# Decoder layer with mixture of experts on one core: read-backs a tile sooner, GpSimd's additions moved within the tile, bias copies moved to the tile's end

## What was changed

Three edits. `Y_AFTER` puts each piece's read-back behind the load of one tile earlier. GpSimd's `add_second(k)` moves from behind the four scatters of tile 26+k to between the third and the fourth scatter of tile 25+k, the same tile in which VectorE makes `add_first(k)`; it waits for that. VectorE's `bias` copy of tile i+2 comes at the end of tile i, right behind the copies `vh`, `number` and `weight` and ahead of `add_first`, where it stood between `gl` and `wl` of tile i+1.

```diff
-Y_AFTER = {27: 0, 28: 1, 30: 2, 32: 3, 34: 4, 36: 5, 38: 6}
+Y_AFTER = {26: 0, 27: 1, 29: 2, 31: 3, 33: 4, 35: 5, 37: 6}
@@ gpsimd, the loop over tiles
                             sent = k + 1
-                    if 0 <= i - SUM_FROM - 1 < len(HALVES):
-                        add_second(i - SUM_FROM - 1)
+                            if k % TQ == TQ - 2 and 0 <= i - SUM_FROM < len(HALVES):
+                                add_second(i - SUM_FROM)
@@ vector
-                def split_w(i):
+                def copy_bias(i):
 
                     dve.wait_ge(w_in[i % NW].sem, w_in[i % NW].val(i // NW))
                     if i >= NY:
                         dve.wait_ge(yT_ok.sem, yT_ok.val(i - NY))
                     nc.vector.tensor_copy(bias[i % NY][:], wraw[i % NW][:, F + FC * D:F + FC * D + FC + 1]).then_inc(bias_ok.sem, 1)
+
+                def split_w(i):
+
+                    if i <= LATE + 1:
+                        copy_bias(i)
                     dve.wait_ge(wh_ok.sem, wh_ok.val(i))
@@ vector, tile()
                     if behind is not None:
                         split_v(behind)
                         read_slots(behind)
+                        if LATE <= i and i + 2 < NT:
+                            copy_bias(i + 2)
```

## The computation

```python
comb = jnp.sum(jax.nn.one_hot(top_i, E, dtype=x.dtype) * gate_probs[..., None], axis=-2)   # top 2 of E = 8
h  = gelu(einsum('bsd,edf->ebsf', x, W1) + b1[:, None, None, :])     # F = 512
eo = einsum('ebsf,efd->ebsd', h, W2) + b2[:, None, None, :]
x  = x + einsum('ebsd,bse->bsd', eo, comb)                           # out, 8192 x 128
```

## Baseline

| what | value |
|---|---|
| time, median of 3 runs (lowest to highest) | 1106.95 us (1094.07 to 1107.13) |
| time of the profiled execution | 1100.43 us |
| its span | 1098.5 us |
| busy PE / DVE / ACT / POOL | 84% / 73% / 72% / 59% |
| PE / DVE / ACT / POOL busy in 1010 to 1020 us | 9.64 / 9.97 / 8.38 / 8.50 us of 10 |
| granted TensorE clock in 970 to 980, 1010 to 1020 and 1030 to 1040 us | 0.75, 1.00, 0.66 |

### Profiler output for the unedited kernel

How to read it: one execution, slowest core, us unless ns; L and a number is a source line. 1 busy time by engine, 2 the same in 40 slices (tenths; PEclk the granted TensorE clock), 3 DMA queues, 4 the chain that set the end, 5 groups by cost and what they waited for, 6 DMA issues and landing times.

```text
span 1098.5 us, 30473 instructions
## 1 busy us (share of the span) xinstructions
PE 922.6 (84%) x11109; PEld 668.7 (61%) x11109; DVE 800.3 (73%) x2203; ACT 796.1 (72%) x1652; POOL 651.7 (59%) x836
## 2 busy tenths in 40 slices
PE   2576778899988989898998889878788999989891
PEld 1344456666656656666666666656566778867661
DVE  2553666777787787787787777576559988889893
ACT  2154467878877877787888767777778799978681
POOL 2353333456676676576576564556457677767675
PEclk9995989999999999999999999999899999989896
DMA  4628877757767766667776761743325577766553
GB/s 101 133 60 148 152 132 142 160 106 159 160 125 155 155 132 154 145 130 152 152 131 148 158 124 51 174 86 97 92 63 145 161 250 233 215 217 211 184 185 105
DMA packets 108140, 158.82 MB, mean 145 GB/s; under 512 B 16829, under 2 KB 82000, under 8 KB 103384
## 3 DMA queue, kind: packets, MB, share of 16 engines
q1 hardware_dynamic: 95640, 137.07, 54.7%
q0 software_dynamic: 9168, 17.21, 5.3%
q10 hardware_dynamic: 3184, 2.60, 0.8%
HBM read 103.12 MB, written 53.78 MB: 143 GB/s over the span
## 4 chain that ended last, share of the span: by engine, by line
PE 44%; DVE 22%; issue 9%; ACT 8%; DMA 7%; POOL 7%; ACTq 1%; SPq 1%; DVEq 0%; POOLq 0%
PE pv L1804 8%; PE sc_m L1779 6%; PE wb L1756 5%; PE wb L1762 5%; PE wb L1751 4%; PE sc_a L1790 3%; DVE gl L1395 3%; DVE negm_m L1180 3%; DVE on L1194 2%; DVE negm_cm L1180 2%; PE pv L2040 2%; DMA cbig<-parts_m 2%; ACT probs L929 2%; DMA ya<-y_d 2%; PE pv L2033 1%
## 5 line engine op out<-in xcount | busy, mean ns | idle before, releaser
L929 ACT ACTIVATE probs<-sc_a 77x512 f32<-77x512 f32 (+1 forms) x512 | 302.1, 597 | 94.8 <-PE sc_a L1790 90.5
L698 POOL DMA_INDIRECT y_d<-yo,row x156 | 169.5, 1086 | 83.8 <-issue 44.0
L1180 DVE TENSOR_REDUCE negm_m<-sc_m 128x4 f32<-128x512 f32 x256 | 170.8, 683 | 44.5 <-PE sc_m L1779 41.6
L689 POOL DMA_INDIRECT xs_d<-xrow,slot_i x128 | 135.7, 1060 | 105.9 <-PE sc_a L1790 65.7
L1804 PE MATMUL pv<-probs,big 128*32 128x128 f32 x4096 | 170.5, 286 | 2.3 <-issue 2.1
L1180 DVE TENSOR_REDUCE negm_cm<-sc_m 128x4 f32<-128x308 f32 x256 | 116.2, 470 | 76.9 <-PE sc_m L1779 75.5
L1395 DVE TENSOR_TENSOR gl<-g,gh 128x512 fp32r<-128x512 f32 x156 | 109.2, 708 | 27.2 <-ACT g L1078 27.1
L1779 PE MATMUL sc_m<-qkbig 48*128 48x128 bf16 x1024 | 105.0, 233 | 24.7 <-DVE negm_m L1180 14.8
L1804 PEld LDWEIGHTS pv<-probs,big 128*32 128x32 f32 x4096 | 99.5, 111 | 39.1 <-ACT probs L929 14.1
L1779 PEld LDWEIGHTS sc_m<-qkbig 48*128 48x128 bf16 x1024 | 61.6, 100 | 92.3 <-DVE negm_m L1180 48.2
L1790 PE MATMUL sc_a<-qkbig 51*128 51x128 bf16 x1024 | 102.9, 227 | 7.6 <-ACT probs L929 7.4
(11 more groups left out here) (240 smaller groups left out, 2338.8 us busy)
## 6 DMA issues: line engine op xcount, KB each, us to landing
wraw<-W_dram SPq DMA_DIRECT2D x39, 516.0 KB, 4.5
xg<-xs_d SPq DMA_DIRECT2D x39, 260.0 KB, 2.7
ya<-y_d SPq DMA_DIRECT2D x14, 512.0 KB
stk_q<-parts_q SPq DMA_DIRECT2D x16, 384.0 KB, 2.5
stk_k<-parts_k SPq DMA_DIRECT2D x16, 384.0 KB, 2.7
qkbig<-stk_q SPq DMA_DIRECT2D x32, 192.0 KB
qkbig<-stk_k SPq DMA_DIRECT2D x32, 192.0 KB
stk_cq<-parts_cq SPq DMA_DIRECT2D x16, 384.0 KB, 2.7
```

The source lines that it names most:

```text
L689: nc.gpsimd.indirect_dma_start(out=xs_d, in_=xrow[b % 2][:, c // 2, c % 2, :], in_offset=None, out_offset=bass.IndirectOffsetOnAxis(ap=slo ...
L698: nc.gpsimd.indirect_dma_start(out=y12_d, in_=yo[i % NY][:, c, :], in_offset=None, bounds_check=2 * B * S - 1, oob_is_err=False, out_offse ...
L929: nc.scalar.activation(probs[e % 4][0:rows], sc_a[e % 2][0:rows], ACT.Exp, scale=scale)\
L1180: nc.vector.tensor_reduce(out=negm[n][:, s, HG * g + 4 * half:HG * g + 4 * half + 4], in_=sc_m[u % 2][:, 0:4 * cols].rearrange("p (j k) -> ...
```

## A guess before measuring

GpSimd's round of 7.03 us was taken to bound the tiles with additions: 14 us less, 18 with cheaper scatters, 16 taken with the tail unchanged. From 1106.95 us that gave 1091, stated as 1090 us, 8 in 10 between 1080 and 1099.

## Timing with the edit

New time over old: 0.9866, so faster.

The kernel after takes 1088.97 us (median of 20 runs, 1081.94 to 1097.19) against 1106.47 us before (20 runs beside them, 1093.80 to 1113.83): ratio 0.9866, 95% interval 0.9835 to 0.9897. The ratio compares fast runs alone, leaving out those over 1.5% above the fastest of their kernel, and is not the quotient of the two medians, which would be 0.984, or 17.5 us. The profiled execution took 1089.81 us, its span 1087.7 us.

What follows compares the result with a forecast made beforehand.

Steps and rivals of the forecast that it cites:

- the waits: VectorE's two waits for the read-back, 5.9 us together, 2.9 us of it ahead of the first addition, would be covered.
- the held copy: `vh` on VectorE, 1.88 us beside GpSimd's 1.32 us addition against 0.46 us in tiles without additions, would be freed.
- the floor that its sum was built on: In tiles with additions, GpSimd's four scatters and an addition take 7.03 us without a pause, limiting the gain.
- VectorE sets the pace, and part of it is not work: Tiles 25 to 38, about the last 130 us: VectorE sets the pace, its copy `vh` held 1.88 us by GpSimd's addition.
- The copy no longer waits, since the addition falls on two-operand work: GpSimd's addition goes behind the tile's copies, where VectorE has only two-operand work for some 4 us.
- A read-back a tile sooner covers both waits: Both waits of about 3 us go; the piece that must see tile 28's last scatter gains less.
- GpSimd won't keep up; its round takes 7.03 us: The loop's 22 us, and 2.9 more, are not all gained: GpSimd's four scatters and addition take 7.03 us.
- The last scatter: End of GpSimd's chain: twelve rounds to 1055.8, an addition and 13 scatters to 1073.7 us, against 1087.9 before.
- the forecast 14: 14 us less to the end of GpSimd's scatters with rounds of 7.03 us; 18 with rounds of 6.7 us.
- It would have ended slower: Fourth scatter, held behind VectorE's sum, delays `written`, read-backs and loads some 1 us a tile: 1115 us; slower given 0.02.

## Afterwards

### Why the prediction was right

The time was: 1090 us was forecast, within 2% and faster, and 1088.97 us was measured. Its reasons held in part: the waits and the held copy were right, the floor that its sum was built on, GpSimd's round, was not, and that the sum came out so near owes something to luck.

The main cause of the gain is that the sums read back from DRAM arrive before VectorE needs them. With the earlier read-backs as the only edit, the stretch from VectorE's first addition to the end, with the wait ahead of it, fell from 127.8 to 118.3 us, 9.5 of the 13.7 us of the whole change, and the kernel measured 0.993 of before. The waits themselves were 5.9 us. About 3.0 us are slower tiles behind them: the second interval between additions behind each wait was 9.38 and 9.42 us, where 7.66 is the pace. The last 0.6 us lie in the tail. TensorE's granted clock was 0.75 of full speed in 970 to 980 and 0.66 in 1030 to 1040 us before, and 1.00 in both after (the third figure from the end of each line, by stretches of 10 us):

```profile
970.00:980.00 10.00, 9.99 (x51) 7.97 (x49) 9.47 (x20) 9.54 (x17) 5.65 (x4) 1.00 0.81 269
1030.00:1040.00 10.00, 9.84 (x48) 7.50 (x46) 9.97 (x20) 9.24 (x18) 8.59 (x8) 1.00 0.64 210
```

The clock's part in the slower tiles was not measured by itself. With the bias copies as the only edit the second stop was a wait of 1.77 us instead of 2.98, the clock in 1030 to 1040 us stayed at 1.00, and the second interval behind it was 8.91 us with another wait of 1.20 in it, so 7.7 us without.

The second cause is 4.2 us of the stretch, and two edits make it together, GpSimd's addition moved and the bias copy moved: the tiles with additions went from 7.66 to 7.10 us each, 92.0 to 85.7 us over twelve, and the tail gave 2.1 of the 6.3 us back. Neither edit does it alone. GpSimd's move alone measured 0.998 of before, the bias copies' move alone 0.9998; with the bias copy put back where it was in the changed kernel a tile took 7.69 us and the kernel 1091.92, with GpSimd's addition put back 7.61 to 7.66 us and 1094.23. This part rests on the traces: those two kernels, at ratios of 0.9898 (0.9831 to 0.9966) and 0.9913 (0.9877 to 0.9949), are not told from the changed one (0.9835 to 0.9897) by the times.

Point by point:

- "VectorE sets the pace, and part of it is not work": right. `vh`, a copy that GpSimd's addition had held, fell from 1.88 to 0.43 us.
- "The copy no longer waits, since the addition falls on two-operand work": right for the copies, but those instructions are held as well. In the trace after, the two `gl` (VectorE subtractions, both inputs in SBUF) behind `xl` take 2.13 us from start to start instead of 1.20. The hold shrank from 1.47 to 0.93 us a tile, it did not vanish.
- The bias copy was given no part of its own. It has one: left where it was, between `gl` and `wl`, it is what the addition meets, and its 128x5 elements then take 1.70 us.
- "A read-back a tile sooner covers both waits": right. For the piece that must see tile 28's last scatter the gain is less, as said: its load was issued at 1010.79 us and its read-back only at 1015.50, but its addition at 1022.87 did not wait.
- "GpSimd won't keep up; its round takes 7.03 us": the number was near (7.10 measured), the reason was not. This is the step that failed. 0.40 us less work for VectorE made a tile 0.40 us shorter, to 6.70, with all of GpSimd's work in place, so GpSimd's round was no floor at 7.03. That round itself holds lengthened scatters, of 1.26 and 1.50 us where 0.97 is the least; with all at the least it would be about 6.6 us (four starts of 1.28 and one of 1.47, an estimate), and a floor there was not ruled out. And with two memsets in place of the addition, 1.0 us of GpSimd's time in place of 1.3 and nothing read, a tile took 6.56 us on average. The round is common to both engines: VectorE's 6.17 us of work and a hold. More work for GpSimd does lengthen it: a memset of 0.54 us made a tile 0.48 or 0.73 us longer, by where it stood.
- The last scatter was forecast to end at 1073.7 us, 14 sooner than the 1087.9 read from the profile before. That reading was of the last but one; the last runs from 1088.18 to 1089.15 us. In the changed kernel it runs from 1078.35 to 1079.32, 9.8 us sooner and 5.6 later than forecast: 2.9 us since the first addition started at 973.58 in this execution, not at about 970.7; 2.1 since GpSimd took 86.5 us from its first to its 13th addition, not 84.4, that first addition alone being 2.86 us long; and 0.5 in the 13 scatters at the end. Since an execution's start shifts by as much, the 13.7 us of the stretch are the better measure of the forecast 14.
- It would have ended slower if the fourth scatter, now behind GpSimd's addition, delayed SyncE's queue. The queue waited 4.2 us for scatters ahead of one read-back (issued at 1015.50 us), and VectorE did not wait for it.

The Trainium skill, in "SBUF — State Buffer", section "Who interferes with whom", says that a VectorE instruction with two SBUF inputs contends with a GpSimd instruction that reads SBUF and not with one that only writes it, and that one with at most one SBUF input, outside the two-port modes, does not contend. The runs agree: `gl` and `wl` (both inputs in SBUF) are held by 0.9 to 1.5 us beside GpSimd's addition and not beside its memsets, and `xl`, which reads one input from PSUM, takes its 0.68 us though the addition begins beside it. The same section has copies in a two-port mode fully blocked. `vh` at 1.88 us and the bias copy at 1.70 us, beside an addition of 1.31, fit this; that they ran in that mode is not shown by itself.

What stays open: why the addition settles on one instruction of VectorE in one execution (beside `xl`, 7.10 us a tile) and on another in the next (`wl`, 7.26 us), though GpSimd's first addition starts 0.77 us behind VectorE's in both. And with both additions made by VectorE the stretch in the trace is 6 to 8 us shorter (108.0 against 114.1 and 115.7 us), yet the times were 1090.25 and, for the changed kernel beside it, 1089.73 us; with 7 and 6 runs, whose intervals are some 10 us wide, it is open whether the 6 us are given back elsewhere or hidden in the spread.

### What to carry to other kernels

When an operation of GpSimd that reads SBUF runs beside a busy VectorE, ask which VectorE instruction it will meet, not only how long it is: here an instruction with one input in SBUF lost nothing by it, two-input ones lost 0.9 to 1.5 us, and a copy, of 4, 5 or 512 columns alike, about 1.5 us, more than the addition's own 1.31. Move it and every copy near it together, since moving it alone only handed the hold to the next copy here. An engine that shows no pause is not thereby the bound: take work from each engine in turn and see which cut shortens the round.

### What the runs showed that was not expected

- A copy of 128x5 elements, 0.08 us from start to start when free, took 1.69 to 1.70 us in every steady tile once GpSimd's addition fell on it.
- 0.54 us more work for GpSimd behind its addition made a tile 0.73 us longer (7.83 us), the addition then falling on `wl`, and ahead of it 0.48 us longer (7.58 us), the addition beginning later behind `xl`.
- GpSimd's first addition met four two-input instructions of VectorE in a row. In one execution it shows 2.86 us from 974.35 us and ended 1.23 us behind the start of `xl` at 975.98, as if kept out until then; in another, with the same start, it took 1.67 us and held `wl` instead.
- Scatters of GpSimd take up to 1.5 us instead of 0.97 at the same places of every tile, even where GpSimd makes no addition at all (with both additions made by VectorE, the scatter at 1015.52 us took 1.50, beside `gl`, `xl` and `gl`). In the tail of the changed kernel they take 0.97 us while VectorE is idle, and 1.41 at 1075.37 us, beside VectorE's sums. Which instruction lengthens them was not isolated.
